# Delta rule: v copied unscaled and scaled by its root where R is made, v turned a level earlier, the copies of the inverse moved behind the first copy of the next pass

**Profile.** The page is one execution under the profiler, slowest core; times in us unless marked ns, Lnnn a source line. Parts: engine busy times, 40 slices in busy tenths (PEclk is TensorE's granted clock), DMA queues, the critical chain, the costliest instruction groups (busy, mean ns, idle before and its releaser), DMA issues. The chain is left out here.

```text
span 2643.1 us, 96669 instructions
## 1 busy us (share of the span) xinstructions
PE 2301.5 (87%) x38362; PEld 1719.4 (65%) x38362; DVE 1664.2 (63%) x4410; ACT 1417.4 (54%) x3266; POOL 1168.1 (44%) x1478
## 2 busy tenths in 40 slices
PE   4969786699999999998999999899989999996696
PEld 2435464577777767777777777677777777775364
DVE  4673355476767667776777677676767766776512
ACT  1142213466656666665666666666656665664312
POOL 0002002455555556655565555555555655562100
PEclk9979898699999999999999999999999999997798
DMA  1054830000000000000000000000000000000100
GB/s 59 0 180 122 262 84 16 12 11 8 11 5 11 5 11 5 11 13 5 11 5 11 5 11 5 11 5 13 11 5 11 5 12 5 11 5 1 49 1 32
DMA packets 23886, 69.73 MB, mean 26 GB/s; under 512 B 6850, under 2 KB 16291, under 8 KB 19491
## 3 DMA queue, kind: packets, MB, share of 16 engines
q1 hardware_dynamic: 22690, 60.89, 7.6%
q0 software_dynamic: 768, 2.62, 0.3%
HBM read 58.78 MB, written 4.72 MB: 24 GB/s over the span
## 5 line engine op out<-in xcount | busy, mean ns | idle before, releaser
L1827 POOL TENSOR_TENSOR da_kqP<-da_kqP,da_dec 128x512 f32<-128x512 f32 x449 | 530.8, 1182 | 653.4 <-PE bank L1217 562.4
L1399 DVE SCALAR_TENSOR_TENSOR da_y<-bank,da_hc,da_y 128x511 f32<-128x511 f32 (+2 forms) x585 | 433.6, 741 | 12.0 <-ACT da_y L1621 5.0
L1172 PE MATMUL bank<-da_xs,da_w 128*128 128x512 f16 x1170 | 329.3, 393 | 0.0
L1448 DVE TENSOR_TENSOR da_AT<-bank,da_mask 128x128 f32<-128x128 f32 x385 | 112.1, 291 | 337.4 <-PE bank L1217 312.7
L1252 PE MATMUL bank<-da_MTs,da_Yf 64*64 64x32 f32 x6144 | 256.2, 222 | 75.5 <-ACT da_Yf L1674 61.1
L1830 POOL TENSOR_TENSOR da_kQ<-da_kQ,da_dec 128x256 f32<-128x256 f32 x449 | 306.5, 683 | 0.0
L1252 PEld LDWEIGHTS bank<-da_MTs,da_Yf 64*64 64x64 f32 x6144 | 221.2, 136 | 105.7 <-issue 95.9
L1674 ACT ACTIVATE da_Yf<-bank 128x128 f32<-128x128 f32 x384 | 107.8, 281 | 252.9 <-PE bank L1239 252.7
L1703 ACT ACTIVATE da_U<-bank 128x128 f32<-128x128 f32 x260 | 72.2, 278 | 293.1 <-PE bank L1279 289.6
L1239 PEld LDWEIGHTS bank<-da_M,da_AT 64*64 64x64 f32 x5120 | 177.7, 136 | 78.7 <-issue 55.6
L1239 PE MATMUL bank<-da_M,da_AT 64*64 64x32 f32 x5120 | 213.2, 224 | 0.0
(11 more groups left out here) (298 smaller groups left out, 4794.0 us busy)
## 6 DMA issues: line engine op xcount, KB each, us to landing
ex_wgu<-in_ex_wgu SPq DMA_DIRECT2D x16, 1408.0 KB
ex_wd<-in_ex_wd SPq DMA_DIRECT2D x16, 704.0 KB
da_w_raw<-in_da_w SPq DMA_DIRECT2D x17, 512.0 KB, 3.4
da_wo_raw<-in_da_wo SPq DMA_DIRECT2D x17, 128.0 KB, 2.2
x<-in_x SPq DMA_DIRECT2D x1, 2048.0 KB, 8.1
ex_tab<-ex_xh SPq DMA_DIRECT2D x1, 2048.0 KB, 10.3
ff_w_raw<-in_ff_w SPq DMA_DIRECT2D x1, 2048.0 KB, 9.3
out_x<-x SPq DMA_DIRECT2D x1, 2048.0 KB, 7.5
```

Of the source, the lines that this page charges most:

```text
L1172: mm = mmul(out, w[:, pw, r, :], src[:, px, c, b * L:(b + 1) * L], start=i == 0 and (s >= 3 or c == 0), stop=i == 2 and (s >= 3 or c == KC ...
L1399: v.scalar_tensor_tensor(out=y[:, s, k:L], in0=pj[s][:, 0:L - k], scalar=hc[:, s * TAPS + 3 - k:s * TAPS + 4 - k], in1=y[:, s, k:L], op0=A ...
L1827: g.tensor_tensor(r, r, f[:, :, 0].unsqueeze(1).unsqueeze(3).to_broadcast([P, 2, nb, w_]), ALU.mult).then_inc(scaled, 1)
```

**Old kernel.**

- median of 3 runs: 2661.71 us (2648.43 to 2666.66)
- the profiled execution: 2645.11 us, span 2643.1 us
- granted TensorE clock, mean: 0.944
- TensorE busy: 2301.5 us, 87%
- VectorE busy: 1664.2 us, 63%
- ScalarE busy: 1417.4 us, 54%
- GpSimd busy: 1168.1 us, 44%

**Reference program.**

```python
def step(S, inp):
    qt, kt, vt, gt, bt = inp
    S = S * jnp.exp(gt)[..., :, None]
    u = (vt - jnp.einsum('bhk,bhkv->bhv', kt, S)) * bt[..., None]
    S = S + kt[..., None] * u[..., None, :]
    ot = jnp.einsum('bhk,bhkv->bhv', qt, S)
    return (S, ot)
...
q = l2norm(q.reshape(B, T, H, D)) * D ** (-0.5)
k = l2norm(k.reshape(B, T, H, D))
v = v.reshape(B, T, H, D)
o = kda_scan(q, k, v, g, beta)
```

**Change tried.** v is copied without its root: tiles 1 to 3 in one operation (`keep_v`), tile 0 with its root in another (`scale_v`), after the roots. For tiles 1 to 3 the root is multiplied in where R is made, so `state_r` on VectorE becomes an operation with a scalar for each row, and the roots are kept by parity. The turn of v moves from behind `level_zt(6)` to the end of level 5, and the copy of tiles 1 to 3 before `keep_y(6)`. `spread_mt` of a pass moves from before the roots to behind `keep_y(0)` of the next pass, and `spread_aq` from there to behind `keep_y(5)` of its own pass.

```diff
@@ -1035,7 +1035,7 @@
         Vt = m.sb("da_Vt", [P, 2, TB, DK])
         sg = m.sb("da_sg", [P, 2, L])
         st = m.sb("da_st", [P, 2, 5, TB])
-        rt = m.sb("da_rt", [P, 2, TB])
+        rt = m.sb("da_rt", [P, 3, TB])
         kqP = m.sb("da_kqP", [P, 2, 2, L])
         kQ = m.sb("da_kQ", [P, 2, L])
         kQt = m.sb("da_kQt", [P, TB, DK])
@@ -1119,8 +1119,8 @@
 
 
 
-        CREDIT = {"DVE": ((grownT, 7), (masked, 14), (acc_made, 4)), "ACT": ((v_kept, 1), (mt_spread, 2))}
-        ZEROED = 12
+        CREDIT = {"DVE": ((grownT, 7), (masked, 14), (acc_made, 4)), "ACT": ((v_kept, 2), (aq_spread, 2))}
+        ZEROED = 13
 
         block = ctx.enter_context(nc.Block())
 
@@ -1154,7 +1154,7 @@
                 elif s == 0 and not isinstance(n, int):
                     pe.wait_ge(kq_kept, n)
                 elif s == 3 and not isinstance(n, int):
-                    pe.wait_ge(v_kept, n + 1)
+                    pe.wait_ge(v_kept, 2 * n + 2)
                 elif s == 1 and not isinstance(n, int):
                     pe.wait_ge(gram_v, 2 * n)
                     pe.wait_ge(aq_begun, n)
@@ -1371,11 +1371,11 @@
                     grams(n1, q)
                     level_zt(5, n, p)
                     out_mm(1, n, b, h)
+                    turn_v(n1)
 
                     level_y(6, n, p)
                     pair(0, n1, q)
                     level_zt(6, n, p)
-                    turn_v(n1)
                     turn_kq(n, p)
             n = H * B
             for i in range(TB):
@@ -1478,7 +1478,8 @@
 
             def state_r(i, n, q):
                 dve.wait_ge(r_mm, 3 * n + i)
-                v.tensor_tensor(Rb[:, :], Vt[:, q, i, :], pR, ALU.subtract).then_inc(r_made, 1)
+                v.scalar_tensor_tensor(out=Rb[:, :], in0=Vt[:, q, i, :], scalar=rt[:, q, i:i + 1], in1=pR,
+                                       op0=ALU.mult, op1=ALU.subtract).then_inc(r_made, 1)
 
             def state_s(i, n, q):
 
@@ -1656,17 +1657,18 @@
 
             def roots(n, p):
                 act.wait_ge(stat_v, 4 * n + 1)
-                s_.activation(rt[:, 0, :], st[:, p, 0, :], ACT.Ln).then_inc(rooted, 1)
+                s_.activation(rt[:, 2, :], st[:, p, 0, :], ACT.Ln).then_inc(rooted, 1)
                 act.wait_ge(rooted, 2 * n + 1)
-                s_.activation(rt[:, 1, :], rt[:, 0, :], ACT.Exp, scale=0.5).then_inc(rooted, 1)
+                s_.activation(rt[:, p, :], rt[:, 2, :], ACT.Exp, scale=0.5).then_inc(rooted, 1)
 
             def keep_v(n, p):
+                act.wait_ge(v_turned, n + 1)
+                s_.activation(Vt[:, p, 1:TB, :], pp[0][:, P:].rearrange("p (i t) -> p i t", i=TB - 1),
+                              ACT.Identity).then_inc(v_kept, 1)
+
+            def scale_v(n, p):
                 act.wait_ge(rooted, 2 * n + 2)
-                act.wait_ge(v_turned, n + 1)
-                for i in range(TB):
-                    k = s_.activation(Vt[:, p, i, :], pp[0][:, i * P:(i + 1) * P], ACT.Identity,
-                                      scale=rt[:, 1, i:i + 1])
-                k.then_inc(v_kept, 1)
+                s_.activation(Vt[:, p, 0, :], pp[0][:, 0:P], ACT.Identity, scale=rt[:, p, 0:1]).then_inc(v_kept, 1)
 
             def keep_y(j, n):
                 act.wait_ge(y_mm, 7 * n + j + 1)
@@ -1684,12 +1686,12 @@
                 k.then_inc(mt_begun, 1)
 
             def spread_mt(n, p):
-                act.wait_ge(grownT, 7 * n + 7 + 6)
+                act.wait_ge(grownT, 7 * n + 7)
                 s_.activation(MT[0:HALF, p, :, 0:HALF], MTs[0:HALF, p, :, :], ACT.Identity).then_inc(mt_spread, 1)
                 s_.activation(MT[HALF:P, p, :, HALF:P], MTs[HALF:P, p, :, :], ACT.Identity).then_inc(mt_spread, 1)
 
             def spread_aq(n, p):
-                act.wait_ge(masked, 14 * n + 14)
+                act.wait_ge(masked, 14 * n + 14 + 12)
                 s_.activation(AqT[0:HALF, p, :, 0:HALF], AqS[0:HALF, p, :, :], ACT.Identity).then_inc(aq_spread, 1)
                 s_.activation(AqT[HALF:P, p, :, HALF:P], AqS[HALF:P, p, :, :], ACT.Identity).then_inc(aq_spread, 1)
 
@@ -1733,15 +1735,16 @@
             tanh_gate(0, 0)
             s_.preload_act_table_set("natural_log_exp_and_others")
             begin_mt(0, 0)
+            keep_v(0, 0)
             roots(0, 0)
-            keep_v(0, 0)
+            scale_v(0, 0)
             with act.Fori(0, H) as h:
                 for b in range(B):
                     n, n1, b1, p, q = h * B + b, h * B + b + 1, (b + 1) % B, b % 2, (b + 1) % 2
                     h1 = h + 1 if b == B - 1 else h
                     keep_y(0, n)
+                    spread_mt(n, q)
                     keep_kq(n)
-                    spread_aq(n, q)
                     keep_u(0, n)
                     if b1 == 0:
                         act.wait_ge(w_hi, 3 * h + 6)
@@ -1773,20 +1776,21 @@
                     tanh_gate(n1, q)
 
                     keep_y(5, n)
+                    spread_aq(n, p)
                     silu(2, n1, q)
                     if b1 == B - 1:
                         split_w(h + 1)
                     s_.preload_act_table_set("natural_log_exp_and_others")
                     norm(n)
+                    keep_v(n1, q)
 
                     keep_y(6, n)
                     begin_mt(n1, q)
-                    spread_mt(n, p)
                     roots(n1, q)
-                    keep_v(n1, q)
+                    scale_v(n1, q)
             n = H * B
+            spread_mt(n, 1)
             keep_kq(n)
-            spread_aq(n, 1)
             for i in range(TB):
                 keep_u(i, n)
             square_out(n)
@@ -1831,7 +1835,7 @@
                                 ALU.mult).then_inc(scaled, 1)
 
 
-            for t in (Vt[:, 1, :, :], AqS[:, 1, :, :], MT[:, :, :, :], AqT[:, :, :, :], kqP[:, 1, :, :], kQt[:, :, :], sg[:, 1, :],
+            for t in (Vt[:, 1, :, :], rt[:, :, :], MTs[:, 1, :, :], MT[:, :, :, :], AqT[:, :, :, :], kqP[:, 1, :, :], kQt[:, :, :], sg[:, 1, :],
                       dec[:, 1, :], wo[:, :]):
                 g.memset(t, 0.0).then_inc(zeroed, 1)
             g.memset(st[:, 1, :, :], 1.0).then_inc(zeroed, 1)
```

**Effect.** New time over old: 1.0070, so slower.

The kernel became slower. It takes 2677.3 us in the median of 8 runs (2671.1 to 2683.6), against 2659.3 us for the kernel before in 8 runs of the same series (2648.4 to 2666.9): ratio 1.0070, interval 1.0046 to 1.0094. The profiled execution has a span of 2681.4 us and a mean granted clock of 0.932, against 2643.1 us and 0.944. That pair is 38 us apart, the medians 18 us: the profiled execution after is the slowest of its eight, the one before faster than all of its eight.

The account below looks back on a forecast made before the run. TensorE was taken to carry the delta stage, so only closing or opening its holes counts. The hole's -54 us, R's +12 and the turn's +12 summed to -30 us: 2631 us, range 2605 to 2660.

Parts of the forecast that it names:

- the hole at the boundary of two passes: TensorE's 0.92 us wait before level 0's second product, for ScalarE's copy of Y; closes nearly whole, -54 us.
- the form with a scalar: VectorE's subtraction making R takes 347 against 283 ns, three times a pass, TensorE waiting each time: +12 us.
- the earlier turn: Turn of v ahead of level 6 delays level 0's pair products and GpSimd's scaling: 0.2 us a pass, +12 us.
- the 0.33 us hole ahead of level 6: TensorE's idle time at level 6, into which the moved turn of v was said to fall partly.
- The way to the other side that was named: Copies of the inverse before U's first product and longer R cost more than the hole gives: near 2675 us.

**Why the prediction was wrong.**

**Main cause.** The turn of v, moved from behind level 6 to the end of level 5, makes GpSimd's scaling of kQ collide with VectorE's split of the next head's weights, and TensorE's waits there are followed by stretches at the lower clock. Of 63 passes in the traces, each from the second product of level 6 to the next, the 16 at a split took 43.2 us longer (458.7 to 501.9 us): the scaling took 2.15 us in them instead of 0.85, and 85.3 us ran at the lower clock instead of 6.8. The seven passes at a start of TensorE's loop (one in eight passes) took 13.6 us longer, and the 40 others 24.5 us less. With the turn and the copy behind it put back, the kernel takes 2610.0 us instead of 2677.3. With only the split moved out of the way, the changed kernel became about 45 us faster. The turn moved alone in the kernel before makes 2726.8 us of 2652.8, most of it by the clock, which was low for 256.0 us instead of 105.8.

**That the hole at the boundary of two passes closes, for 54 us.** The step is right, the term a little large. TensorE's wait for the copy of Y fell from 57.9 to 10.8 us; of the 57.9, 45.4 lay at the boundary and are gone, the rest lay before other levels. Over the 63 passes the boundary's part is 48 us. With the copies of the inverse and of the masked q part moved and nothing else, the kernel before took 2608.6 us, 51 less.

**That the form with a scalar makes R 64 ns longer, for 12 us.** Right. It takes 342 instead of 283 ns; with the plain subtraction the three levels that hold a step for R were 0.06 us shorter each, and TensorE waited 11 us less for R. The median of that kernel fell by only 5 us, which the intervals do not resolve.

**That the earlier turn costs an estimated 0.2 us a pass, 12 us.** This step failed, in its size and in the durations that it held fixed (next paragraph). The prediction had seen that GpSimd's scaling is awaited already, and put part of the turn into the 0.33 us hole ahead of level 6. Only 0.16 us were hidden there; the stretch to level 6 grew by 0.44 us (2.88 to 3.32), since four transposes take 0.60. At its old place the turn was free: it lay behind the start of GpSimd's two scalings, where TensorE had nothing else to do. Without it the wait for them grew from 0.27 to 0.69 us. So the term is about 28 us instead of 12. That alone would have left a gain: the passes without low clock fell from 28.82 to 28.48 us in the median.

**What no term of the sum held: the collision and the clock.** The prediction took every duration from the rows as fixed, but how long GpSimd's scaling takes depends on when it starts against the split. With the split moved behind the collection of output, the kernel after fell from a ratio of 1.007 to 0.990, about 45 us, and the scaling was 0.85 us in every pass. The Trainium skill says in "SBUF — State Buffer", section "Who interferes with whom", that a VectorE instruction with two inputs in SBUF contends with a GpSimd instruction that reads SBUF, that the ports they share are an exclusive lock, and that the order of issue decides who blocks. The traces agree that one stands back for the other: when the scaling started 0.37 us ahead of the split, it took 0.85 us and the split 1.56; when it started 0.23 us ahead, it took 2.16 us, the split 1.24, and it ended 0.69 us behind the split. The order of issue they don't show: the scaling's record starts first both times, and a lead shorter by 0.14 us turned which of the two stood back. The clock had no term either, although the mean granted clock was 0.944 before the change. With three transposes that nobody reads in the wait before the pair products of level 1, the kernel did more and took 2646.6 us, 31 less, with 102.4 us of low clock instead of 170.7.

Put together for the 63 passes, as an estimate from these figures: the hole -48 us, the turn +28, R +11, 16 collisions with 0.92 us more of waiting (1.61 against 0.69) +15, 65 us more of low clock at most +32. That is at most 38 us slower; the traces are 32 us apart.

**The way to the other side that was named,** copies of the inverse and a longer R that cost more than the hole gives, near 2675 us, met the time (2677.3) by luck and not the cause: the copies moved alone gained 51 us, and R cost 11.

**What to carry to other kernels.**

Before work is moved ahead, look at what it stands behind now: work that lies in the shadow of another engine's chain is free, and moved in front of that chain's start it costs its length less what falls into a hole there (here 0.44 of 0.60 us). Ask of each engine that the move shifts what it will then run beside, above all VectorE and GpSimd. Where the profile shows stretches of low clock, look at the waits in front of them: here a wait of 1.70 us was followed by 6.8 us at the lower level, and a median over all passes hid it. Change one order at a time, as here one of the moves alone was worth 1.8% and the whole change cost 0.7%.

**What the runs showed of the hardware.**

TensorE's granted clock fell at waits that were short. In the kernel after the change, low clock of 6.8 us began 0.5 us before a wait of 1.70 us had ended. In the kernel with the turn alone moved, an ordinary boundary has waits of 0.76 and 0.61 us, 0.6 us apart, and 53 of 63 passes hold some time at the lower level. Counted over the kernels, by the median of TensorE's wait at the boundary (before the pair products of level 1 and the second product of level 0 together):

| kernel and passes | wait us | passes with low clock |
|---|---|---|
| turn and its copy put back, ordinary | 0.27 | 0 of 40 |
| copies of the inverse alone moved, ordinary | 0.26 | 5 of 40 |
| after, ordinary | 0.69 | 3 of 40 |
| before, with a split | 0.94 | 2 of 16 |
| before, ordinary | 1.05 | 11 of 40 |
| after with the wait filled, with a split | 1.14 | 10 of 16 |
| turn alone moved, ordinary | 1.37 | 31 of 40 |
| after, with a split | 1.61 | 16 of 16 |
| turn alone moved, with a split | 1.82 | 15 of 16 |

Three transposes a pass that nobody reads, which shorten the wait after the change from 0.69 to 0.22 us in ordinary passes and from 1.61 to 1.14 at a split, gave 31 us back. The wait alone does not decide: before, 0.42 and 0.94 us in the boundary at 1304 us were followed by ten microseconds at a clock of 1.00. What decides the single pass was not found.

In every kernel the seven passes in which TensorE's loop starts over hold 54.6 to 71.7 us of low clock, whatever was moved.

GpSimd's scaling of kQ (128x256, f32) and VectorE's split (128x1024) ran beside each other in all 16 passes with a split of seven kernels. Where the scaling started 0.36 to 0.39 us ahead, it took 0.84 to 0.87 us (before, turn put back, copies alone moved). Where it started 0.03 to 0.24 us ahead, it took 1.98 to 2.18 us and ended 0.69 to 0.71 us behind the split, whatever its start (after, R by subtraction, wait filled, turn alone moved).
